# An audio tower on one core: the first FFN pass and W_o in float32, sums of values as accumulating transposes

**Profile.** One profiled execution on the slowest core, in us unless ns is written; L12 is line 12 of the kernel. 1 busy time (PEld: TensorE's weight loads), 2 busy tenths in 40 slices (PEclk: granted clock), 3 DMA queues, 4 the chain that ended last, 5 costly groups with the idle time before them and its releaser, 6 DMA issues.

```text
span 323.2 us, 4008 instructions
## 1 busy us (share of the span) xinstructions
PE 284.8 (88%) x1428; PEld 242.1 (75%) x1428; DVE 184.7 (57%) x297; ACT 95.0 (29%) x157; POOL 114.7 (35%) x87
## 2 busy tenths in 40 slices
PE   2989769968596999999269999899999999999994
PEld 0468648858475877767168999779999999999993
DVE  2676999999939676453808425676342333234313
ACT  4452011023101200404305123253543343344320
POOL 0474886109646000000876204542223223222310
PEclk9999979995979999999969999999999999999999
DMA  6902796604571034445306300242732442340003
GB/s 235 416 13 42 165 304 148 192 30 111 165 179 37 0 107 188 142 150 165 127 2 274 118 0 0 99 184 69 275 124 97 137 155 97 106 163 22 0 0 98
DMA packets 17903, 39.90 MB, mean 123 GB/s; under 512 B 2208, under 2 KB 10656, under 8 KB 17376
## 3 DMA queue, kind: packets, MB, share of 16 engines
q1 hardware_dynamic: 17600, 39.32, 37.6%
q10 hardware_dynamic: 288, 0.39, 0.3%
HBM read 34.46 MB, written 5.24 MB: 123 GB/s over the span
## 4 chain that ended last, share of the span: by engine, by line
PE 54%; DVE 16%; issue 15%; POOL 6%; DMA 4%; ACT 2%; SPq 2%; DVEq 0%; POOLq 0%; ACTq 0%
PE ps L203 42%; PE ps L1026 4%; PE ps L1081 3%; DVE prod L238 3%; DVE sm L720 3%; POOL prod L242 3%; POOL wvo L363 2%; DMA bias_raw<-b_tok 2%; SPq L276 1%; DVE xn L683 1%; PE ps L995 1%; DVE rstd L680 1%; DMA q_all<-regroup 1%; DMA regroup<-rot 1%; PE ps L1101 1%
## 5 line engine op out<-in xcount | busy, mean ns | idle before, releaser
L203 PE MATMUL ps<-xT,wgu 128*128 128x384 f32 (+1 forms) x528 | 91.0, 329 | 9.3 <-POOL wgu L363 8.8
L203 PEld LDWEIGHTS ps<-xT,wgu 128*128 128x128 f32 x528 | 87.4, 192 | 12.6 <-issue 9.8
L860 DVE TENSOR_TENSOR gu<-silu,ps 128x256 f32<-128x256 f32 (+1 forms) x32 | 15.6, 487 | 80.4 <-PE ps L203 45.1
L363 POOL TENSOR_TENSOR wd<-stage,wd 128x512 fp32r<-128x512 f32 x22 | 34.7, 1581 | 73.0 <-ACT wd L471 73.0
L203 PE MATMUL ps<-wd,hT 128*128 128x512 f32 x180 | 45.0, 393 | 0.0
L203 PEld LDWEIGHTS ps<-wd,hT 128*128 128x128 f32 x180 | 33.2, 188 | 6.1
L203 PE MATMUL ps<-wvo,xT 128*128 128x512 f32 x120 | 32.3, 425 | 5.7 <-issue 3.2
L1081 PE MATMUL ps<-xf,stage 128*128 128x256 f32 x160 | 36.1, 380 | 0.7 <-ACT xf L562 0.7
L1081 PEld LDWEIGHTS ps<-xf,stage 128*128 128x128 f32 x160 | 30.3, 190 | 8.4 <-issue 1.9
L203 PEld LDWEIGHTS ps<-wvo,xT 128*128 128x128 f32 x120 | 24.2, 206 | 12.1 <-POOL wvo L363 3.4
L1026 PE MATMUL ps<-const,prod 128*128 128x128 f32 x220 | 28.1, 292 | 4.8 <-DVE prod L242 4.8
(11 more groups left out here) (84 smaller groups left out, 308.3 us busy)
## 6 DMA issues: line engine op xcount, KB each, us to landing
stage<-w_ffn SPq DMA_DIRECT2D x32, 768.0 KB, 4.4
regroup<-rot SPq DMA_DIRECT2D x40, 64.0 KB, 2.5
regroup<-v_out SPq DMA_DIRECT2D x20, 64.0 KB, 2.0
stage<-w_k SPq DMA_DIRECT2D x1, 1024.0 KB, 7.2
stage<-w_q SPq DMA_DIRECT2D x1, 1024.0 KB, 9.6
stage<-w_v SPq DMA_DIRECT2D x1, 1024.0 KB, 11.7
stage<-w_o SPq DMA_DIRECT2D x1, 1024.0 KB, 13.6
k_all<-regroup SPq DMA_DIRECT2D x4, 256.0 KB, 2.9
```

The costliest lines, as they stand in the source:

```text
L203: ins = pe.matmul(dst, lhs[a], rhs[b], start=first and n == 0, stop=last and n == 2)
L363: pool.tensor_tensor(dst, src, f32(hi), ALU.subtract).then_inc(done, 1)
L860: dve.tensor_tensor(gu[:, ring, cols], silu[:, ring, cols], ps[:, up, at:at + P * TILES[p]], ALU.mult)\
```

**Starting point.**

| | us |
|---|---|
| median of 3 runs | 321.85 |
| lowest and highest | 320.62 and 329.65 |
| the profiled execution, own time | 325.02 |
| its span in the trace | 323.2 |
| TensorE (PE) busy | 284.8 |
| VectorE (DVE) busy | 184.7 |
| GpSimd (POOL) busy | 114.7 |
| ScalarE (ACT) busy | 95.0 |
| PE idle from 70 us to 217 us behind GpSimd's low parts of block weights | 8.8 |
| PE idle there behind VectorE's value products | 4.8 |
| PE idle there behind VectorE's norm output | 3.8 |

**Computes.**

```python
h = patches @ W_tok.T + b_tok                      # 640 x 512
q, k, v = (layernorm(h) @ W.T for W in (Wq, Wk, Wv))   # 16 heads of 32; q and k are rotated
scores = causal(q @ k.T / sqrt(32))                # 10 x 10 for each signal and head
mask = heavy_key(softmax(scores)) | (abs(i - j) <= 1)
attn = softmax(where(mask, scores, min)) @ v
h = h + attn @ Wo.T
gate, up = split(layernorm(h) @ w_gate_up.T)       # 2048 each
out = h + (silu(gate) * up) @ w_down.T
```

**Change tried.** All 16 blocks of pass A are whole, so their weights, tokens and inner products are no longer split. W_o is whole too: it has a buffer of its own in the memory that W_v held, loaded after the last projection, and the attention output is copied once instead of split. The sums of values are transposes (`is_transpose=True`) that accumulate. In the norms VectorE adds epsilon and makes -var/2, and GpSimd keeps only the power. GpSimd waits for VectorE's value products of group 0, and for the output of each of the first two second norms, before it goes on. W_o of tile 1 comes before the second unit's sums; the norm of tile 1 comes before the rotation of ("k", 4); the first two blocks of pass A are computed for tile 1 first and then for tile 0; the sums of unit 2 come behind block 3.

The diff, cut to its core (`wvo_hi`, `wvo_lo` become `wv_hi`, `wv_lo`; the semaphores of the split operands lose their pass A; the memory plan has `wo` over `wv` and `attn`, `xf` over `xT`):

```diff
             value_out(2)
             value_in(2)
-            sp.wait_ge(wvo_lo, KT)
+            block_load(3)
+            sp.wait_ge(wv_lo, KT)
             block_load(2)
+            sp.wait_ge(project_mm, len(PROJECT))
+            sp.dma_start(wo[:, :, :].rearrange("p k n -> p (k n)"), w_o).then_inc(dma_wo, 16)
             value_out(3)
             value_in(3)
             value_out(4)
             value_in(4)
-            sp.wait_ge(wvo_lo, 2 * KT)
-            block_load(3)
             pair(3)
             pair(4)
 
             for i in range(NB):
-                if i < WHOLE:
-                    sp.wait_ge(down_mm[A], i + 1)
-                else:
-                    sp.wait_ge(wgu_lo[A], i + 1 - WHOLE)
-                    sp.wait_ge(wd_lo[A], i + 1 - WHOLE)
+                sp.wait_ge(down_mm[A], i + 1 if i < NB - 1 else NB - 1 + TILES[A])
                 block_load((i + SLOTS) % NB)
...
             def power(n):
 
                 t = NORMS[n][1]
-                pool.wait_ge(ln_mv, n + 1)
-                pool.tensor_scalar(var[:, t], mv[:, t, 1:2], EPS, None, ALU.add).then_inc(ln_var, 1)
                 pool.wait_ge(ln_var, n + 1)
                 pool.tensor_tensor(rs0[:, t], var[:, t], neghalf[:, :], ALU.pow).then_inc(ln_pow, 1)
...
             scores(0, 5)
             scores(0, 7)
             scores(0, 9)
+            pool.wait_ge(pv_dve, len([i for g, i in VALUES if g == 0 and (g, i) not in POOL_VALUES]))
             rotation_sum(6)
-            for k in range(KT):
-                lo_vo(1, k)
+            rotation_sum(7)
+            power(LN2[1])
+            pool.wait_ge(xn_ready, LN2[1] + 1)
             values(0, 9)
-            rotation_sum(7)
+            power(LN2[0])
+            pool.wait_ge(xn_ready, LN2[0] + 1)
             rotation_sum(8)
+            rotation_sum(9)
             values(0, 8)
-            rotation_sum(9)
-            power(LN2[1])
-            power(LN2[0])
             scores(1, 5)
             scores(1, 7)
             values(1, 8)
             values(1, 7)
             values(1, 4)
-            lo_gu(WHOLE, WHOLE % SLOTS)
-            lo_gu(WHOLE + 1, (WHOLE + 1) % SLOTS)
-            lo_down(WHOLE, WHOLE % 2, WHOLE % SLOTS)
-            lo_block(12, 0)
-            lo_block(13, 1)
             power(LN2[2])
             power(LN2[4])
-            lo_block(14, 2)
             power(LN2[3])
-            lo_block(15, 3)
...
             def hi_attn(u):
                 act.wait_ge(pv_mm, VALUES.index((UNITS[u][0], UNITS[u][3][-1])) + 1)
...
-                split_hi(xT[:, 0, :, columns(u)],
-                         ps[:, UNIT_BANK[u], :].rearrange("p (k n) -> p k n", k=KT)[:, :, GB * a:GB * b], attn_hi)
-
...
+                split_hi(attn[:, :, columns(u)],
+                         ps[:, UNIT_BANK[u], :].rearrange("p (k n) -> p k n", k=KT)[:, :, GB * a:GB * b], attn_sb)
+
+            def whole_tokens(t):
+                act.wait_ge(xnT_mm, LN2[t] + 1)
+                split_hi(xf[:, :, P * t:P * (t + 1)], ps[:, LN2_BANK[t], :].rearrange("p (k n) -> p k n", k=KT), xf_sb)
...
-            hi_vo(1)
             act.wait_ge(neghalf_set, 1)
             act.activation(warm[:, :], neghalf[:, :], ACT.Silu)
             hi_attn(0)
             hi_attn(1)
-            hi_attn(2)
-            rotation_done(act)
-            for t in (1, 0):
-                act.wait_ge(xnT_mm, LN2[t] + 1)
-                act.activation(xf[:, :, P * t:P * (t + 1)], ps[:, LN2_BANK[t], :].rearrange("p (k n) -> p k n", k=KT), ACT.Copy)\
...
+            whole_tokens(0)
+
...
+            def first_pass(i):
+                silu_gate(A, i, i % 2)
+
...
+            for i in range(4):
+                first_pass(i)
+            hi_attn(2)
+            for i in range(4, 7):
                 first_pass(i)
             exponential(3)
-            for i in range(6, 9):
+            for i in range(7, 9):
                 first_pass(i)
             exponential(4)
             for i in range(9, 12):
...
                     step(dve.tensor_tensor(h[:, t], ps[:, WO_BANK[t], :], h[:, t], ALU.add))
                 step(dve.bn_stats(stats[:, t], h[:, t]))
                 dve.bn_aggr(mv[:, t], stats[:, t]).then_inc(ln_mv, 1)
+                dve.wait_ge(ln_mv, n + 1)
+                dve.tensor_scalar(var[:, t], mv[:, t, 1:2], EPS, None, ALU.add).then_inc(ln_var, 1)
+                dve.wait_ge(ln_var, n + 1)
+                step(dve.tensor_scalar(half[:, t], var[:, t], -0.5, None, ALU.mult))
 
             def normalise(n):
                 t = NORMS[n][1]
                 dve.wait_ge(ln_pow, n + 1)
 
-                step(dve.tensor_scalar(rs1[:, t], var[:, t], rs0[:, t], rs0[:, t], ALU.mult, ALU.mult))
-                step(dve.tensor_scalar(rs2[:, t], rs1[:, t], -0.5, 1.5, ALU.mult, ALU.add))
-                step(dve.tensor_tensor(rstd[:, t], rs0[:, t], rs2[:, t], ALU.mult))
+                step(dve.tensor_scalar(rs1[:, t], half[:, t], rs0[:, t], rs0[:, t], ALU.mult, ALU.mult))
+                step(dve.tensor_scalar(rstd[:, t], rs1[:, t], 1.5, rs0[:, t], ALU.add, ALU.mult))
                 if n >= 2:
                     dve.wait_ge(xnT_mm, n - 1)
...
             values(0, 5, 4, 3, 2, 1, 0)
             rotate("q", 3)
+            statistics(LN2[1])
+            normalise(LN2[1])
             rotate("k", 4)
+            statistics(LN2[0])
+            normalise(LN2[0])
             rotate("q", 4)
-            low_attn(0)
-            low_attn(1)
-            statistics(LN2[1])
-            statistics(LN2[0])
-            normalise(LN2[1])
-            normalise(LN2[0])
-            low_attn(2)
...
                 cols = slice(0, P * TILES[p])
                 (up, at) = UP[p][ring]
-                if p == A and 2 <= i < WHOLE + 2:
+                if p == A and i >= 2:
...
                 scores(1, i)
-            rotation_done(dve)
             first_pass(0)
+            first_pass(1)
             scores(1, 4)
-            first_pass(1)
+            first_pass(2)
             scores(1, 5)
             scores(1, 6)
-            first_pass(2)
+            first_pass(3)
             scores(1, 7)
             scores(1, 8)
-            first_pass(3)
+            first_pass(4)
             scores(1, 9)
-            first_pass(4)
+            first_pass(5)
             softmax_in(3)
-            first_pass(5)
-            low_tokens(1)
+            first_pass(6)
             softmax_out(3)
-            first_pass(6)
-            low_tokens(0)
             heavy_keys()
...
-                        ins = pe.matmul(dst, products(i)[:, j], cut["ident"], start=j == 0, stop=j == i)
+                        ins = pe.matmul(dst, products(i)[:, j], cut["ident"], start=j == 0, stop=j == i, is_transpose=True)
                     ins.then_inc(pv_mm, 1)
 
             def project_out(t, units, last):
-                pe.wait_ge(wvo_lo, 2 * KT)
-                pe.wait_ge(attn_lo, units)
+                pe.wait_ge(dma_wo, 16)
+                pe.wait_ge(attn_sb, units)
                 read_out(*last)
                 for k in range(KT):
-                    ins = mm3(pe, ps[:, WO_BANK[t], :], [xT[:, a, k, P * t:P * (t + 1)] for a in range(2)],
-                              [wvo[:, a, k] for a in range(2)], k == 0, k == KT - 1)
+                    ins = pe.matmul(ps[:, WO_BANK[t], :], attn[:, k, P * t:P * (t + 1)], wo[:, k],
+                                    start=k == 0, stop=k == KT - 1)
...
             value_sums(0, ("norm", 4))
+            project_out(1, 1, ("projection", ("v", 3)))
             value_sums(1, ("norm", 3))
-            project_out(1, 1, ("projection", ("v", 3)))
             project_out(0, 2, ("projection", ("v", 4)))
-            value_sums(2, ("projection", ("k", 3)))
-            transposes(LN2[1], ("unit", 0))
-            transposes(LN2[0], ("unit", 1))
-
-            def gate_up(p, i, ring):
-
-                pe.wait_ge(wgu_lo[p], i + 1 - (WHOLE if p == A else 0))
-                at = P * FIRST[p]
-                for up, (bank, col) in enumerate((GATE[p][ring], UP[p][ring])):
-                    if p == Z and up and isinstance(i, int) and i == 1:
+
+            def gate_up_whole(i, *tiles):
+
+                slot, ring = i % SLOTS, i % 2
+                pe.wait_ge(dma_stage[slot], stage_count(A, i, slot))
+                a, b = P * tiles[0], P * tiles[-1] + P
+                for bank, at in (GATE[A][ring], UP[A][ring]):
+                    for k in range(KT):
+                        w = D * (at > 0) + P * k
+                        ins = pe.matmul(ps[:, bank, at + a:at + b], stage[:, slot, w:w + P], xf[:, k, a:b],
+                                        start=k == 0, stop=k == KT - 1)
+                    if 0 in tiles:
+                        ins.then_inc(gu_mm[A], 1)
+
+            def down_whole(i):
+
+                pe.wait_ge(gu_prod[A], i + 1)
+                last = i == NB - 1
+                for u in range(TILES[A]):
```

(156 more changed lines are left out.)

150 lines of the change are left out of this document (59 added, 91 removed).

**Effect.** Run time went down by 5.7%.

The changed kernel took 303.12 us, the median of 4 runs (301.3 to 304.0), against 324.89 us for the kernel before, the median of 4 runs that include those of the front. The ratio is 0.943, with a 95% interval of 0.934 to 0.952: faster by 5.7%. The time of the kernel before moves from run to run (320.1 to 330.0 us over this study) together with its mean granted clock (0.976 in a run of 320.1 us, 0.952 in one of 328.96 us); all ratios leave out the runs over 1.5% above the fastest of their kernel, so they are not the quotients of the medians beside them.

A forecast was written before the change was run, and what follows sets the result against it. It took the kernel from 70 to 216 us as bound by a VectorE and GpSimd chain to the first FFN block, then by TensorE with one stall; 321.85 - 10.5 - 9 = 302.4 us, predicted 302 us, range 295 to 311 us.

The forecast's parts named there:

- The stall: From 154.0 to 175.25 us, stall and blocks 10 and 11: two whole blocks fill 10.6 of 21.2 us, saving about 10.5 us.
- The start: From 70 us: first two gate-and-up blocks, ending at 112.75 us, end 9 to 13 us sooner; counted 9 us net.
- the sums that move behind it: Sums of the third unit, now later than the start, take back 2.1 us of its gain.
- The estimate that VectorE's six value products take half their 7.66 us: In the start, VectorE's six value products, 7.66 us beside GpSimd's split of W_o, take half of that alone.
- From the sums of unit 3 (behind block 11) to the second pass: Four whole blocks cost 4.1 us more, three W_o 2.0 us more, 55 sums as transposes 6.1 us less: nothing in all.
- A whole block: TensorE price of one float32 block: 7.17 / 2 + 1.72 = 5.3 us, against 4.27 us for a split one.
- The way to the other side: First pass no sooner, transposes no cheaper, stall kept: about 330 us; slower by over 2% was given 0.03.
- The second pass: The second FFN pass, at the end of the kernel, was forecast to stay as it is.

**Why the prediction was right.**

The forecast was 302 us; the kernel took 303.12 us, and before and after stand in a ratio of 0.943 (0.934 to 0.952). The main cause is that TensorE reaches the first FFN pass sooner and goes through it without a stall. In the profiled executions the first down product (TensorE's first product with the weights behind the gate) moved from 112.75 to 98.21 us, and the wait for the split weights of block 10, 8.8 us long, went: from that product to the second pass TensorE was idle for 10.2 us before and is for 0.06 us now.

That the total came so close is in part luck. The forecast took off 19.5 us; the terms read from the two traces add up to 23.7 us, as the start and the stretch before the second pass gave more than forecast and the stall less. But the ratio stands for only 18.3 us, since the profiled execution of the kernel before took 325.02 us where the ratio goes by 321.2 us, and the profiled one of the changed kernel was its quickest. Each size below holds for that pair of traces.

- The stall (TensorE waiting, from 154.0 us on, for the split weights of block 10). The forecast took 10.5 us for it. It was worth 8.9 us in the changed kernel (62.5 us from the first down product to the sums became 55.7 us, of which 2.07 us are sums that moved in), and 9.1 us where all blocks of the pass were made float32 alone on the kernel before. The forecast counted from 154.0 us, although TensorE was still busy for 1.83 us behind that. That is the oversized term.
- The start (from 70 us to the first down product). The forecast took 11 us for it before the sums that move behind it (2.1 us, measured 2.07 us). It was worth 14.5 us. The estimate that VectorE's six value products take half their 7.66 us when GpSimd is quiet was right (3.29 us), and they took no longer in the changed kernel without GpSimd's waits, so it is the missing split of W_o on GpSimd and not a wait that freed them. Three things were not counted. W_o of tile 1 began 11.8 us earlier (89.36 to 77.58 us), 7.0 us of it because VectorE's products ended sooner and 4.8 us because the whole W_o no longer waits for VectorE's rotations and the low part of the attention output behind them. The cheaper sums in front of W_o had been priced for the later 55 sums only: with plain sums put back into the changed kernel the first down product came 4.0 us later. And TensorE's granted clock was 0.88 from 70 us to that product before and is 1.00 now; its mean also differs between runs of the kernel before (0.952 to 0.976), so how much of the 14.5 us is due to the clock is open. That is the undersized term.
- From the sums of unit 3 (behind block 11) to the second pass. The forecast balanced dearer float32 blocks and W_o against cheaper sums and found nothing. The stretch became 2.6 us shorter. A whole block took 5.17 us and not 5.3 us, since the price had come from the first two blocks, whose 7.17 us are more than twice 3.45 us; and 1.45 us of waits, mostly for norm outputs, went to nearly nothing (0.05 us), which the forecast did not count.
- The way to the other side, that the first pass starts no sooner, that an accumulating transpose costs as much as a plain sum and that the value products keep the stall, did not come: the pass started sooner, 45 sums fell from 10.05 to 4.91 us, and the stall went.
- The second pass stayed, 106.9 and 107.2 us.

What the sum of separate terms hides is that the parts are not worth the same alone. Float32 for the whole pass alone gave 0.5% (ratio 0.995, 0.986 to 1.004), although its stall went. The transposes alone gave nothing (ratio 1.006, 1.001 to 1.012); in the changed kernel they are worth 11.8 us, as all 110 sums stand on TensorE's path there. In both runs of one part alone the first gate-and-up products took 10.0 us in place of 7.17 us, at a granted clock near 0.64. With float32 alone nothing was changed ahead of those products, so there the lower clock is a difference between runs and no effect of the edit. With the transposes alone the mean granted clock was 0.936 to 0.942 in all ten runs, under the 0.952 and more of the kernel before, so there it goes with the edit; why it fell is not shown. The clock also cost time where only the order of the start was put back: two waits of 3.31 and 3.02 us, a granted clock of 0.50 from 88 to 98 us, and 5.0 us lost where about 2.7 us would have been the work's share.

The parts of the start measured by undoing them (cheaper sums 4.0 us, order 5.0 us, GpSimd kept busy from the softmax on 5.7 us) add up to 14.7 us beside the 14.5 us gained. That sum is no proof of the shares. They overlap, GpSimd's artificial work fell earlier than the split of W_o did, and these kernels stood up to 1.2 us apart at the first softmax step, ahead of the edits. W_o in float32 was not run by itself, so its share is read from the traces and not measured. GpSimd's explicit waits are a small part: with them taken out the first down product still came at 102.45 us, and of the 4.2 us that it came later about 1.3 us stood beside GpSimd's work.

**What to carry to other kernels.**

Cheaper work on an engine pays in full only where that engine is not waiting: making the sums transposes was worth nothing on the kernel before and 11.8 us on the changed one, so remove the waits first or judge both together. Splitting an operand costs more than its instructions: its low part stands in the queue of the engine that makes it, behind all that comes first there (4.8 us ahead of W_o here). When two engines share elementwise work, look for rows that last as long as the neighbour's instruction whatever their own size; if the slowed one is on the chain, let the other wait. Price a stall from the row where the engine really stops, and a block from one in the steady part of the loop.

**What the runs showed of the hardware.**

- An accumulating float32 transpose of 128x128 is recorded once and takes 0.11 us, where a product with the identity is recorded as two matmuls and takes 0.22 us.
- VectorE instructions of 0.23 to 0.49 us with two SBUF operands took 1.19 to 1.45 us beside GpSimd subtractions of 1.3 us; a reduction beside them kept its 0.24 us. A `tensor_scalar` of 128x512 with one large operand was slowed as well, from 0.55 to 1.99 us, beside a value product of GpSimd, and one of 128x8 from 0.17 to 0.84 us.
- TensorE's granted clock can take back a saving: with the cheaper sums alone it was 0.62 from 70 to 88 us, where it was 0.81 with the dearer ones, and the first down product came 3.3 us later for less work.
- The stretch from 106 to 114 us had a granted clock of 1.00 in one profiled run of the kernel before, and 0.64 in that of a kernel which does the same up to there.
- The same 26 transposes of TensorE, behind waits of 3.44 and 3.70 us, took 5.78 us at a granted clock of 0.50 in one kernel and 3.9 us at 1.00, with a gap of 0.55 us in them, in another.
